# Two GNN layers on one core: the section's one-hot made two beats sooner, row buffers used in another order, and a PSUM bank of its own for the last group of a round

**Trace summary.** How to read it: one execution, slowest core, us unless ns; L and a number is a source line. 1 busy time by engine, 2 the same in 40 slices (tenths; PEclk the granted TensorE clock), 3 DMA queues, 4 the chain that set the end, 5 groups by cost and what they waited for, 6 DMA issues and landing times. The chain is left out here.

```text
span 5457.9 us, 201433 instructions
## 1 busy us (share of the span) xinstructions
PE 4366.4 (80%) x71174; PEld 3655.4 (67%) x71174; DVE 3632.4 (67%) x6083; ACT 3334.8 (61%) x13887; POOL 3834.9 (70%) x3727
## 2 busy tenths in 40 slices
PE   1277777777777777777777775999999999999999
PEld 1266766777677767667776774777777777777775
DVE  8788778887877787777777764444444444444443
ACT  5488888888888888888888853333333333333332
POOL 4277777777777777777777747777777777777774
PEclk7688888888888888888888877999999999999999
DMA  1333333433343333222322224444444444444443
GB/s 65 128 109 108 111 101 111 108 110 102 109 110 105 108 92 79 77 79 79 82 77 80 77 82 112 113 111 111 113 108 111 111 113 111 111 113 109 109 111 81
DMA packets 530594, 550.73 MB, mean 101 GB/s; under 512 B 121200, under 2 KB 492048, under 8 KB 529527
## 3 DMA queue, kind: packets, MB, share of 16 engines
q1 hardware_dynamic: 369093, 430.11, 27.3%
q0 software_dynamic: 116800, 94.44, 9.0%
q10 hardware_dynamic: 44640, 25.42, 1.9%
HBM read 457.36 MB, written 92.22 MB: 101 GB/s over the span
## 5 line engine op out<-in xcount | busy, mean ns | idle before, releaser
L617 POOL DMA_INDIRECT g<-table,stage x2100 | 2062.5, 982 | 873.0 <-issue 593.2
L654 POOL DMA_INDIRECT slot_attributes<-g,stage_slot x1550 | 1669.0, 1077 | 554.7 <-issue 457.1
L783 ACT ACTIVATE xres<-xres,quad 128x98 f32<-128x98 bf16 x4160 | 1176.3, 432 | 98.1 <-PE ps L1502 97.7
L793 ACT ACTIVATE ea<-ps,rows 128x64 f32<-128x64 f32 x5096 | 1145.6, 367 | 91.5 <-PE ps L1520 89.2
L1520 PE MATMUL ps<-rows 128*64 128x64 f32 x20384 | 910.4, 243 | 186.0 <-DVE rows L1188 185.9
L1520 PEld LDWEIGHTS ps<-rows 128*64 128x64 f32 x20384 | 809.8, 153 | 233.3 <-DVE rows L1188 218.5
L863 ACT ACTIVATE relw<-ps 128x448 f32<-128x448 f32 x434 | 236.7, 545 | 1191.8 <-PE ps L1585 1054.9
L1531 PE MATMUL ps<-rel_b,ea 128*64 128x112 f32 x10192 | 832.7, 287 | 139.6 <-ACT ea L793 134.3
L1531 PEld LDWEIGHTS ps<-rel_b,ea 128*64 128x64 f32 x10192 | 684.8, 154 | 176.7 <-ACT ea L793 164.8
L1188 DVE TENSOR_SCALAR rows<-rows,lo_col 128x896 f32<-128x896 bf16 x728 | 499.3, 686 | 452.6 <-PE ps L1520 450.5
L901 DVE TENSOR_TENSOR rel_b<-ps,rows 128x784 f32<-128x784 f32 x728 | 704.9, 968 | 59.5 <-PE ps L1531 59.4
(11 more groups left out here) (193 smaller groups left out, 6061.9 us busy)
## 6 DMA issues: line engine op xcount, KB each, us to landing
rows<-cell_rows SPq DMA_DIRECT2D x1162, 224.0 KB
slot_attributes<-g SPq DMA_DIRECT2D x62, 784.0 KB
relw<-slot_attributes SPq DMA_DIRECT2D x434, 112.0 KB
g<-table,stage POOLq DMA_INDIRECT x2100
ea<-in_edge_attr_dram SPq DMA_DIRECT2D x315, 80.0 KB
g<-in_edge_attr_dram ACTq DMA_DIRECT2D x310, 80.0 KB
slot_attributes<-g,stage_slot POOLq DMA_INDIRECT x1550
table<-rows SPq DMA_DIRECT2D x20, 312.5 KB
```

Source lines behind the costliest of these rows:

```text
L617: nc.gpsimd.indirect_dma_start(out=g[:, s, j, :], out_offset=None, in_=table_dram[L][:, :], in_offset=bass.IndirectOffsetOnAxis(ap=stage[: ...
L654: nc.gpsimd.indirect_dma_start(out=ea_dram[:, :], out_offset=bass.IndirectOffsetOnAxis(ap=stage_slot[:, c:c + 1], axis=0), in_=ea_out[:, u ...
L783: last = nc.scalar.mul(cells_kw[s % RING][:, j, v, :], cell_oh[:, k, :], kv_row[:, v, k:k + 1])
L793: last = nc.scalar.mul(found[:, g % 2, n, :], found_p(g)[:, n, :], slot_w[:, m:m + 1])
```

**Timings so far.**

| | before |
|---|---|
| median of 3 runs | 5456.64 us |
| the profiled execution, own time | 5460.2 us |
| its span | 5457.9 us |
| mean granted TensorE clock | 0.904 |
| PE (TensorE matmul) busy | 4366.4 us, 80% |
| DVE (VectorE) busy | 3632.4 us, 67% |
| ACT (ScalarE) busy | 3334.8 us, 61% |
| POOL (GpSimd) busy | 3834.9 us, 70% |

**Computes.**

```python
h = jnp.maximum(_layernorm(x, axis=-1), 0.0)
# layer 0
degs = jax.ops.segment_sum(jnp.ones_like(edge_w), dst, num_segments=N_NODES)
norm = jnp.where(degs > 0, jax.lax.rsqrt(degs), 0.0)[:, None]
msg = (h * norm)[src] * edge_w[:, None]
agg = jax.ops.segment_sum(msg, dst, num_segments=N_NODES)
x = x + (agg * norm) @ weight.T + b
# layer 1
h = jnp.maximum(_layernorm(x, axis=-1), 0.0)
msg = jax.nn.relu(h[src] + edge_attr @ We + be)
aggr = jax.ops.segment_sum(msg, dst, num_segments=x.shape[0])
x = x + jax.nn.relu((h + aggr) @ W1 + b1) @ W2 + b2
```

**Patch.** The section's one-hot is made after beat 1 and weighed after beat 2 (before: after beats 3 and 4). The seven groups of a round take the three one-hot buffers `lo_oh` in the order 0, 1, 2, 0, 1, 2, 1 (before: 0, 1, 2, 0, 1, 2, 0), so the next round's group 0 follows group 3 in its buffer. Found rows of the last group get PSUM bank 0 and an SBUF buffer of their own; its `sum_rows` comes after the next pass's first `find_rows`. The section's sum is added after beat 6 (before: after beat 5). The value sort of beats 5 and 6 stands behind the rest of its beat.

```diff
+    SLOT_AT, HOT_AT, FOUND_AT, PAIR_AT = (0, 1, 2, 3, 0, 1, 2), (0, 1, 2, 0, 1, 2, 1), (0, 1, 0, 1, 0, 1, 2), (0, 1, 0, 1, 0, 1, 0)
...
-        found = eamem[:, 0:2 * GT * D].rearrange("p (u m d) -> p u m d", u=2, m=GT)
+        found = [eamem[:, u * GT * D:(u + 1) * GT * D].rearrange("p (m d) -> p m d", d=D) for u in range(2)]
...
+        m, at = part(m, at, GT * D)
+        found.append(m.rearrange("p (m d) -> p m d", d=D))
...
         def found_p(g):
-            return ps[:, 1 + g % 2, 0:GT * D].rearrange("p (m d) -> p m d", d=D)
+            return ps[:, (1, 2, 0)[FOUND_AT[g]], 0:GT * D].rearrange("p (m d) -> p m d", d=D)
...
-        def done_before(b, g, ring):
-
-            if g >= ring:
-                return NGRP * b + g - ring + 1
-            last = max(n for n in range(NGRP) if n % ring == g)
-            return NGRP * b - NGRP + last + 1
+        def done_before(b, g, at):
+
+            sooner_here = [n for n in range(g) if at[n] == at[g]]
+            if sooner_here:
+                return NGRP * b + sooner_here[-1] + 1
+            return NGRP * b - NGRP + max(n for n in range(NGRP) if at[n] == at[g]) + 1
...
             def weigh_rows(r, g):
                 act.wait_ge(b_found, NGRP * r + g + 1)
-                wait(act, b_agg, done_before(r, g, 2))
+                wait(act, b_agg, done_before(r, g, FOUND_AT))
...
-                    wait(dve, b_found, done_before(r, g, 3))
-                    nc.vector.tensor_scalar(lo_oh[:, g % 3, :, :, :].rearrange("p m h q -> p (m h q)"), lo_rows[:, u, :],
+                    wait(dve, b_found, done_before(r, g, HOT_AT))
+                    nc.vector.tensor_scalar(lo_oh[:, HOT_AT[g], :, :, :].rearrange("p m h q -> p (m h q)"), lo_rows[:, u, :],
...
                         rank_in_partition(i)
+                    if gathers:
+                        mark_window(0, NB * TPR + i * TILES).then_inc(oh_made, 1)

                     find(2, 3)
                     if sorts:
                         choose_starts(i)
                         fold_starts(i)
+                    if gathers:
+                        weigh_window(i)

                     find(3, 4)
-                    if gathers:
-                        mark_window(0, NB * TPR + i * TILES).then_inc(oh_made, 1)
                     if sorts:
                         rank_in_cells(i)

                     find(4, 5)
                     if sorts:
                         mark_places(i)
-                    if gathers:
-                        weigh_window(i)
...
                     if gathers:
-                        add_section(i, i - 2)
+                        base = start_of_section(i)

                     find(6, 7)
+                    if gathers:
+                        add_section(i, i - 2, base)
...
             def turn_sorted(r):
                 pe.wait_ge(b_evac, r + 1)
                 wait(pe, b_lo, r)
+                wait(pe, b_msg, NGRP * r - NGRP)
...
                 pe.wait_ge(b_hot, NGRP * r + g + 1)
-                wait(pe, b_msg, done_before(r, g, 2))
+                wait(pe, b_msg, done_before(r, g, FOUND_AT))
+                if FOUND_AT[g] == 2:
+                    pe.wait_ge(b_lo, min(r + 2, NB) if isinstance(r, int) else r + 2)
+                    if isinstance(r, int) and r == NB - 2:
+                        pe.wait_ge(left_ready, 1)
+                    pe.sem_inc(turn, 1)
...
                     if finds:
                         find_rows(i - 2, beat)
+                    if beat == 0 and within(i, 3, NB + 2):
+                        sum_rows(i - 3, NGRP - 1)
                     if beat == 0 and turns:
                         turn_sorted(i - 1)
                     if beat == 1 and sorts:
                         count_cells(i)
                     if finds and beat >= 1:
                         sum_rows(i - 2, beat - 1)
-                    if sorts:
-                        for s in {5: (0, 1), 6: (2, 3, 4)}.get(beat, ()):
-                            sort_values(i, s)
...
                         window_sums(g, 0, win(0))
-                if finds:
-                    sum_rows(i - 2, NGRP - 1)
+                    if sorts:
+                        for s in {5: (0, 1), 6: (2, 3, 4)}.get(beat, ()):
+                            sort_values(i, s)
```

More of the change, by code:

```diff
@@ L485, in spread_rows @@
             def spread_rows(r, g):
-                wait(sp, b_hot, done_before(r, g, SLOTS))
+                wait(sp, b_hot, done_before(r, g, SLOT_AT))
                 sp.dma_start(lo_rows[:, g % SLOTS, :], lo_dram[one(r), g * GW:(g + 1) * GW].rearrange("o e -> (o e)")
@@ L536, in second_layer @@
                         u = k % SLOTS
-                        sp.wait_ge(b_hot, done_before(NB + i, k, SLOTS))
+                        sp.wait_ge(b_hot, done_before(NB + i, k, SLOT_AT))
                         if k == 0:
@@ L542, in second_layer @@
                         rows_k = ea_dram[bass.ds(i * SLOT_ROWS + k * P * GT, P * GT), :].rearrange("(p c) d -> p (c d)", c=GT)
-                        wait(sp, c_tr, 2 * done_before(i, k, SLOTS))
+                        wait(sp, c_tr, 2 * done_before(i, k, SLOT_AT))
                         sp.dma_start(slot_ea[:, u, :], rows_k).then_inc(c_ea_loaded[u], 16)
@@ L792, in weigh_rows @@
                     m = g * GT + n
-                    last = nc.scalar.mul(found[:, g % 2, n, :], found_p(g)[:, n, :], slot_w[:, m:m + 1])
+                    last = nc.scalar.mul(found[FOUND_AT[g]][:, n, :], found_p(g)[:, n, :], slot_w[:, m:m + 1])
                 last.then_inc(b_msg, 1)
@@ L861, in second_layer @@
                         act.wait_ge(b_found, n + NGRP * NB + 1)
-                        act.wait_ge(b_agg, done_before(NB + i, k, 2))
+                        act.wait_ge(b_agg, done_before(NB + i, k, PAIR_AT))
                         nc.scalar.activation(found1[:, k % 2, :, :], found1_p(k), ACT.Relu).then_inc(b_msg, 1)
@@ L1192, in mark_nodes @@
                     dve.wait_ge(b_d, r + 1)
-                    wait(dve, b_agg, done_before(r, g, 2))
+                    wait(dve, b_agg, done_before(r, g, PAIR_AT))
                     mul(slot_oh[:, g % 2, :, :], iota_d.unsqueeze(1).to_broadcast([P, GT, DW]),
@@ L1205, in add_round, with start_of_section, add_section @@
                     mul(a, a, round_p, ALU.add).then_inc(b_added, 1)
-                def add_section(i, rounds_added):
-                    base = dve.value_load(meta_row[0:1, one(NB * SECTIONS + i)], min_val=0, max_val=N - 1)
+                def start_of_section(i):
+                    return dve.value_load(meta_row[0:1, one(NB * SECTIONS + i)], min_val=0, max_val=N - 1)
+                def add_section(i, rounds_added, base):
                     wait(dve, b_added, rounds_added)
@@ L1288, in mark_rows1 @@
                     dve.wait_ge(b_lo_loaded[u], (r + NB) * (16 * uses) + (32 if k >= SLOTS else 16))
-                    dve.wait_ge(b_found, done_before(NB + r, k, 3))
-                    nc.vector.tensor_scalar(lo_oh[:, k % 3, :, :, :].rearrange("p m h q -> p (m h q)"), lo_rows[:, u, :],
+                    dve.wait_ge(b_found, done_before(NB + r, k, HOT_AT))
+                    nc.vector.tensor_scalar(lo_oh[:, HOT_AT[k], :, :, :].rearrange("p m h q -> p (m h q)"), lo_rows[:, u, :],
                                             lo_col[:, 0:1], None, ALU.is_equal).then_inc(b_hot, 1)
@@ L1294, in mark_nodes1 @@
                     dve.wait_ge(c_in, r + 1)
-                    dve.wait_ge(b_agg, done_before(NB + r, k, 2))
+                    dve.wait_ge(b_agg, done_before(NB + r, k, PAIR_AT))
                     mul(slot_oh[:, k % 2, :, :], iota_d.unsqueeze(1).to_broadcast([P, GT, DW]),
@@ L1516, in find_rows @@
                 pe.wait_ge(b_hot, NGRP * r + g + 1)
-                wait(pe, b_msg, done_before(r, g, 2))
+                wait(pe, b_msg, done_before(r, g, FOUND_AT))
[4 more added lines that the diff above has]
+                    pe.sem_inc(turn, 1)
                 for n in range(GT):
                     for h in range(2):
-                        last = nc.tensor.matmul(found_p(g)[h * POS:(h + 1) * POS, n, :], lo_oh[:, g % 3, n, h, :],
+                        last = nc.tensor.matmul(found_p(g)[h * POS:(h + 1) * POS, n, :], lo_oh[:, HOT_AT[g], n, h, :],
                                                 tab[:, h * HALF + g * GT + n, :], start=True, stop=True)
@@ L1530, in sum_rows @@
                     h = n % 2
-                    last = nc.tensor.matmul(round_p[h * D:(h + 1) * D, :], found[:, g % 2, n, :], slot_oh[:, g % 2, n, :],
+                    last = nc.tensor.matmul(round_p[h * D:(h + 1) * D, :], found[FOUND_AT[g]][:, n, :], slot_oh[:, g % 2, n, :],
                                             start=(g == 0 and n < 2), stop=(g == NGRP - 1 and n >= GT - 2))
@@ L1573, in find_rows1 @@
                 pe.wait_ge(c_ev, 2 * (NGRP * i + k) + 2)
-                pe.wait_ge(b_msg, done_before(NB + i, k, 2))
```

(4 more changed lines are left out.)

**Outcome.** The kernel after takes 5300.15 us (median of 4 runs, 5296.85 to 5303.93) beside 5456.75 us of the kernel before on the same chip.

A forecast was written before the change was run, and what follows sets the result against it. GpSimd's loop was taken to bound layer 0's rounds once compute's waits went: 0.2 us times 62 early rounds and 0.7 us times 42 late ones, some 40 us saved, giving 5412 us, range 5350 to 5448.

The forecast's parts named there:

- The two waits: Layer 0's rounds: TensorE's 3.89 us for the section's one-hot and VectorE's for find 6 vanish; compute loses some 3 us.
- GpSimd holds the pass afterwards: Layer 0: after the change GpSimd's loop sets rounds of about 28.7 us early and 27.9 us late.
- GpSimd's own turn: GpSimd's loop of scatters, landing, ScalarE's reload, load and next scatters: 28.66 us early, 27.93 us late.
- the load's wait: GpSimd's wait before its scatters for the single buffer's reload: expected in every round, 1.36 us in the one read.
- The opposite rival: GpSimd's loop: load back within the five gathers' 6.8 us, 1.4 us less a round, near 5320 us; no chance given.
- The rival on the other side: GpSimd's loop: denser VectorE work slows scatters 0.02 us each, 0.3 us a round, ending near 5470 us; slower 0.07.

**Why the prediction missed.**

The kernel after took 5300 us, and the forecast range ended at 5350 us.

**The two waits go: right, with sizes too high.** The forecast said that TensorE's wait of 3.89 us a pass for the section's one-hot, and VectorE's wait for the last `find_rows`, would vanish, and that compute would lose some 3 us a pass. The first is gone and the second nearly so (125.9 us in 31 passes before, 5.3 us in 33 after). But the 3.89 us was one pass; the mean is 3.0 us (94.0 us in 31 waits). And other waits came in their place, the largest VectorE's for ScalarE's casts, 2.6 us a pass. With one in five of the attribute scatters issued, so that GpSimd can't hold the pass, the kernel before takes 27.94 us a pass and the kernel after 25.62 us: 2.3 us, of which 2.1 come from the one-hot's beat alone. That the wait reached the next pass through the value sort and ScalarE's last casts was argued; no run moves the sort alone.

**GpSimd holds the pass afterwards: right.** With the scatters cut to one in five the kernel after falls from 5300 to 5125 us, so GpSimd's indirect DMAs, and not compute, set its pass of 27.4 us. With the one-hot put back the same cut changed nothing (5335 and 5332 us), so it is not that fewer scatters make compute faster.

**GpSimd's own turn: this is the step that failed.** The forecast read a turn of 28.66 us early and 27.93 us late from passes in which GpSimd waited for nothing from compute, took these for its own pace, and said that every pass would have the load's wait. So it allowed 0.2 and 0.7 us a pass, some 40 us. Measured, the pass is 27.40 us early and 27.31 us late. Before, GpSimd waited 97.5 us ahead of its scatters for the load, in 53 waits; after, a single wait of 20.4 us near the end of the layer is left (before, too, one of the 53 stood there, with 19.8 us). In the passes that the forecast read, which GpSimd held (call them held), the last scatters landed late (the reload was mostly issued 2.8 to 3.2 us after the scatters' end); in the passes between it was 1.5 us, and in the kernel after it is 1.5 us as a rule. With 1.5 us and a load of some 5.4 us (issued at 1538.19, GpSimd free to go on at 1543.58 in the kernel before) the buffer is full 6.9 us after the scatters' end. The first gather begins 0.6 us after that end and the five take 6.6 us, so the load is back just before they are done. The fifteen scatters were also 0.64 us shorter. The forecast took the bad kind of pass for the rule.

**The rivals.** The opposite rival, a load that is back within the gathers, stood at 5320 us and outside the range. It has the right outcome for the wait but not the reason: it wanted ScalarE to be ready sooner, yet in the held passes ScalarE already stood idle for the landing (1.56 us in one). What changed is that the scatters land on time. The rival on the other side, scatters made slower by denser VectorE work, went the other way: fifteen took 20.49 us before and 19.85 after.

**The main cause of the measured outcome.** The change takes the compute loop down from 27.94 to 25.62 us, well under GpSimd's turn, so that GpSimd runs at its own pace of 27.4 us where the two together had taken 28.88 us: 1.48 us a pass less, times 104 some 154 of the 157 us. Before, compute at 27.94 us and GpSimd at 27.4 to 27.7 us (estimates, the first from the kernel after, the second from GpSimd's instructions and gaps before without the waits; GpSimd was not run without compute) were nearly equal and got in each other's way. They waited for each other in turn: in one pass ScalarE for a late landing and GpSimd for the late load (1.56 and 1.36 us), in the next GpSimd for ScalarE's staging copy (1.66 us). Of GpSimd's gain 1.0 us a pass is such waiting and some 0.45 us is indirect DMAs that take less time. Either half of the change is enough for most of this: the one-hot's beat alone took 5322 us, the rest alone 5335 us. The rest alone works differently: it takes only 0.31 us off the compute loop, but it ends the interference (with 15 scatters and with 3 it takes the same time, 5335 and 5332 us).

**What stays open.** Why the last scatters land late in the held passes. It is not mainly the row copies' traffic: with an eighth of their bytes the lateness fell only from about 2.95 to 2.68 us and the kernel from 5458 to 5438 us. It goes with VectorE's node one-hot lying over the end of the last scatter: 26 of 29 such passes late and 1 of 23 others, and with the thin copies 32 of 34 and none of 19. But with the one-hot's beat alone other passes were late too, by less, and nothing was run that moves this one instruction alone. Open, too, is what makes up the 0.9 us by which the kernel before was slower than its compute loop alone. Its long passes, 29.8 to 30.2 us, are also those with a lower granted clock of TensorE, 0.83 beside 0.88 to 0.94 in most of the shorter ones between them, and no run tells the clock's share from that of the waits. Nor does a run take the rest of the change apart: buffer order, the last group's own bank and the later sums and sort were only run together.

**What to carry to other kernels.**

Where two loops of nearly equal length share a pass and wait for each other in alternate passes, neither kind of pass shows either loop's own pace. Measure each by thinning the other out, as the runs with three scatters in place of fifteen did here, before saying what a cut in one is worth. A cut can be worth more than the difference of the two lengths, since the interference goes too, and two cuts that each remove it do not add.

**What the runs showed of the hardware.**

GpSimd's issue of an indirect DMA takes longest beside VectorE instructions with two 16-bit inputs in SBUF, and is not stretched beside the two largest ones with an input in PSUM. Means over the kernel before, 1200 to 2100 us, by what VectorE ran for over 0.1 us of the same time (an indirect DMA beside several instructions counts for each, so a row can owe its mean to a neighbour: beside `rows<-rows` alone the mean is 1.02 us in 20, beside `rel_b<-ps,rows` alone 0.97 us in 9):

```
VectorE instruction over it                       mean us of the indirect DMA
none                                               0.97 (72)
xres<-ps,msg 128x2450 (one input in PSUM)          0.97 (62)
xres<-ps,rows 128x1600 (one input in PSUM)         0.97 (62)
xres<-xres,quad 128x2450 bf16 (both in SBUF)       1.26 (58)
xres<-xres,ea 128x625 bf16 (both in SBUF)          1.43 (24)
oh<-xres 128x1225 bf16 (both in SBUF)              1.50 (32)
xres<-msg 128x625 bf16 (both in SBUF)              1.60 (15)
rows<-rows 128x896 f32<-bf16 (one input, SBUF)     1.12 (246)
rel_b<-ps,rows 128x784 (one input in PSUM)         1.09 (286)
```

The kernel after shows one such pair in its timeline:

```profile
1527.24 0.80 DVE L904 TENSOR_TENSOR xres<-msg 128x625 bf16 x1
1527.33 1.59 POOL L657 DMA_INDIRECT slot_attributes<-g,stage_slot  x1 [0.30 <-issue]
```

The scatter takes 1.59 us where the usual one takes 0.97. The Trainium skill, GPSIMD Engine Reference, section Specifications, says that GpSimd shares its SBUF interfaces with VectorE and contends with instructions that have two SBUF inputs or run in a two-port mode; the means of the two-input rows above agree. GpSimd is the limit here, so the time of its own instructions is part of the pass: fifteen scatters took 20.49 us before and 19.85 after, though the work of both engines is the same. That this difference comes from where VectorE's instructions fall beside them is likely, but no run shows it.

An indirect DMA's end on GpSimd's track is not its landing: the reload that waits for it came 1.5 us later as a rule, and up to 3.3 us later in the held passes of before. The Trainium skill, Perfetto Trace Analysis, section DMA Instruction — SWDGE (GPSIMD), says that the end shown is that of descriptor generation, with the data moved later; that agrees with these delays.
